# Expert layer of a four-layer transformer kernel: the two DRAM sums of the scattered additions replaced by one

**Profile.** One profiled execution on the slowest core, in us unless ns is written; L12 is line 12 of the kernel. 1 busy time (PEld: TensorE's weight loads), 2 busy tenths in 40 slices (PEclk: granted clock), 3 DMA queues, 4 the chain that ended last, 5 costly groups with the idle time before them and its releaser, 6 DMA issues.

```text
span 1409.1 us, 24377 instructions
## 1 busy us (share of the span) xinstructions
PE 1138.9 (81%) x7838; PEld 665.5 (47%) x7838; DVE 852.7 (61%) x3205; ACT 544.6 (39%) x1004; POOL 642.9 (46%) x680
## 2 busy tenths in 40 slices
PE   3487997997897998898898878852699989999970
PEld 2143753653653653653653633621365556666640
DVE  7877865965965965864873863435354555555542
ACT  2432354354354354345346246231133333333330
POOL 2111543753753753744644654656143444544440
PEclk9578998999999999999999999986799999999995
DMA  8816537836836836835934933976999999888869
GB/s 315 211 37 144 171 112 166 294 111 141 318 110 143 319 107 132 307 100 126 312 103 112 288 107 136 357 279 234 362 291 252 245 244 222 153 150 147 145 97 357
DMA packets 137667, 280.30 MB, mean 199 GB/s; under 512 B 15165, under 2 KB 50693, under 8 KB 137162
## 3 DMA queue, kind: packets, MB, share of 16 engines
q1 hardware_dynamic: 74170, 120.97, 28.8%
q10 hardware_dynamic: 44304, 115.09, 24.3%
q0 software_dynamic: 19072, 42.68, 15.6%
HBM read 174.75 MB, written 117.32 MB: 207 GB/s over the span
## 4 chain that ended last, share of the span: by engine, by line
PE 39%; DVE 22%; DMA 15%; issue 10%; ACT 7%; POOL 4%; ACTq 2%; SPq 1%; DVEq 0%; POOLq 0%
PE bank L1768 9%; DMA acc_dram<-y,index 8%; PE bank L1799 5%; DVE probs L1233 4%; PE bank L1031 4%; PE bank L979 4%; ACT probs L682 2%; PE bank L942 2%; PE bank L1751 2%; PE bank L945 2%; DVE shared L1328 2%; DVE shared L1322 2%; PE bank L1003 2%; PE bank L1140 2%; DMA q_stack<-m_dram 2%
## 5 line engine op out<-in xcount | busy, mean ns | idle before, releaser
L552 POOL TENSOR_TENSOR chunks<-chunks 128x512 f16<-128x512 f32 (+1 forms) x192 | 192.5, 1031 | 75.6 <-ACT chunks L706 75.5
L1768 PE MATMUL bank<-ring,xT 128*128 x1140 | 220.7, 331 | 2.1 <-issue 2.1
L1233 DVE CUSTOM_DVE_ANT_0 probs<-bank,mask_q 128x256 f16<-128x256 f32 x512 | 189.2, 419 | 27.3 <-issue 24.9
L1693 POOL DMA_INDIRECT acc_dram<-y,index x95 | 148.8, 1567 | 29.0 <-issue 28.5
L682 ACT ACTIVATE probs<-bank 128x1024 f32<-128x1024 f32 x128 | 128.4, 1027 | 74.1 <-PE bank L945 65.7
L1768 PEld LDWEIGHTS bank<-ring,xT 128*128 128x128 f16 x1140 | 108.0, 98 | 79.2 <-issue 36.4
L923 PE MATMUL bank<-k_stack,q_stack 65*128 65x256 f16 x512 | 107.7, 295 | 34.8 <-DVE row_max L1233 25.0
L1799 PE MATMUL bank<-ring,hT 128*128 x475 | 119.2, 382 | 0.5 <-DVE hT L1924 0.5
L942 PE MATMUL bank<-mask_k,ident 128*128 128x512 f16 x256 | 101.3, 396 | 18.1 <-DMA q_stack<-m_dram 10.1
L1692 POOL TENSOR_TENSOR last_nothing<-ones 1x1 f16<-1x1 f16 x95 | 20.8, 219 | 189.9 <-ACT y L1721 101.6
L1031 PE MATMUL bank<-late,w1t 128*128 128x256 f16 x704 | 100.1, 291 | 3.3 <-ACT late L730 3.2
(11 more groups left out here) (244 smaller groups left out, 2154.1 us busy)
## 6 DMA issues: line engine op xcount, KB each, us to landing
w_dram<-chunks ACTq DMA_DIRECT2D x66, 640.0 KB, 4.0
ring<-w_dram SPq DMA_DIRECT2D x32, 1280.0 KB, 11.0
x_rows<-xs_dram ACTq DMA_DIRECT2D x95, 264.0 KB, 3.8
chunks<-gu ACTq DMA_DIRECT2D x64, 384.0 KB, 4.8
xs_dram<-zeros_dram SPq DMA_DIRECT2D x8, 1056.0 KB, 14.1
q_stack<-q_dram SPq DMA_DIRECT2D x32, 256.0 KB, 7.3
chunks<-da ACTq DMA_DIRECT2D x32, 256.0 KB, 5.4
chunks<-db ACTq DMA_DIRECT2D x64, 128.0 KB, 5.9
```

Of the source, the lines that this page charges most:

```text
L552: ins = pool.tensor_tensor(dst, src, high, ALU.subtract)
L1233: last = dve.tensor_tensor_reduce(out=biased_scores[:, 2 * (u % 2) + r], in0=bank[:, 6 + u % 2, r * SEQ:(r + 1) * SEQ], in1=mask_q[:, qt, ...
L1693: pool.indirect_dma_start(out=acc_dram[u % 2], out_offset=bass.IndirectOffsetOnAxis(ap=index[:, u], axis=0), in_=y32[:, u % XBUFS, :], in_ ...
L1768: last = pe.matmul(bank[:, 2 + u % 2, 0:GU], xT[:, u % XBUFS, lp, ft, :], columns(slot, ft // 2, rp, ft % 2 * GU, GU), start=(ft == 0 and ...
```

**Old kernel.**

- time, median of 3 runs: 1418.13 us (1411.54 to 1418.62)
- profiled execution: its time, its span: 1410.85 us, 1409.1 us
- mean granted clock of PE in it: 0.915
- busy share of the span: PE, DVE, POOL, ACT: 81%, 61%, 46%, 39%
- first and last expert output written by ScalarE (L1721): 1010.48 us, 1364.66 us
- start of the 12th of these outputs: 1051.10 us
- last expert weight load issued, when the 16th expert is done: 1177.1 us
- start of the 43rd output: 1177.07 us
- from the last added row to the end: two sums loaded, added, stored: 1373.2 to 1409.1 us
- GpSimd's waits in the expert layer: for ScalarE's output, for an addition to land: 101.6 us (46 times), 88.1 us (40 times)

**Task.**

```python
logits = x @ router_w.T                       # 2048 tokens, 32 experts
probs = softmax(logits)
rw, sel = top_k(probs, 4)
rw = rw / sum(rw)
for e in range(32):                           # 4 expert rows per token are summed
    w_tok = sum(where(sel == e, rw, 0))
    h = silu(x @ gate_w[e].T) * (x @ up_w[e].T)
    acc = acc + w_tok[:, None] * (h @ down_w[e].T)
x = x + acc
```

**Modification.** One sum `acc_dram`, which begins as the residual, takes all additions. Two blocks of one expert never hold the same token, so an addition waits for the three blocks ahead of it only if its block is an expert's first; otherwise it waits for blocks further back alone (ScalarE's wait for block n - 4 stays). Whether a block is a first one is read on GpSimd from a table, `first_i`, that holds 16 or 0. Each of the first eight blocks waits for the three blocks ahead whatever its expert. The semaphores that count landed additions are four in place of two. Rows that hold no token are added to one of four sets of 128 spare rows, by block number. The zeroing of the second sum is left out, and the end is four DRAM to DRAM copies of the sum to the output, of 1 MB each.

```diff
--- before.py
+++ after.py
@@ -94,7 +94,7 @@
     padbias_dram = dram("padbias_dram", (BATCH, SEQ), F16)
 
 
-    acc_dram = [dram(f"acc_dram{i}", (TOKENS + P, DM), F32) for i in range(2)]
+    acc_dram = dram("acc_dram", (TOKENS + 4 * P, DM), F32)
     zeros_dram = dram("zeros_dram", (P, ROWW), F32)
 
     ctxT_dram = dram("ctxT_dram", (BATCH, P, 2 * FT * SEQ), F16)
@@ -469,7 +469,7 @@
                 store_keys_queries(d)
             if back:
                 sp_wait(s["xn_ready"], b * 6 + 6)
-                sp.dma_start(rows(acc_dram[0][0:TOKENS], b), res[:]).then_inc(s["x3_stored"], 16)
+                sp.dma_start(rows(acc_dram[0:TOKENS], b), res[:]).then_inc(s["x3_stored"], 16)
             if d_too:
                 sp_wait(s["b_ready"], c * UNITS_B + UNITS_B)
                 stack_keys_queries(d)
@@ -482,8 +482,6 @@
                 sp.dma_start(pick(xs_dram.rearrange("(q e c) w -> q c e w", q=BATCH, c=CAP)[:, 0:BS], b),
                              zeros_dram.unsqueeze(1).to_broadcast([P, EXPERTS // BATCH, ROWW])
                              ).then_inc(s["zeros_out"], 16)
-                sp.dma_start(rows(acc_dram[1][0:TOKENS], b),
-                             zeros_dram[:, 0:DM].unsqueeze(1).to_broadcast([P, TT, DM])).then_inc(s["zeros_out"], 16)
 
 
         for i in (0, 1):
@@ -517,11 +515,11 @@
         for i in (3, 4):
             sp.dma_start(raw[i], split[i][0]).then_inc(s["last_loaded"], 16)
         sp.wait_ge(s["zeros_stored"], 16 * (FT + 1))
-        for array in acc_dram:
-            sp.dma_start(array[TOKENS:], zeros_dram[:, 0:DM]).then_inc(s["zeros_out"], 16)
+        sp.dma_start(acc_dram[TOKENS:].rearrange("(n p) d -> p n d", p=P),
+                     zeros_dram[:, 0:DM].unsqueeze(1).to_broadcast([P, 4, DM])).then_inc(s["zeros_out"], 16)
         all_steps(step)
         sp.wait_ge(s["x3_stored"], BATCH * 16)
-        sp.wait_ge(s["zeros_out"], (2 * BATCH + 2) * 16)
+        sp.wait_ge(s["zeros_out"], (BATCH + 1) * 16)
         for u in range(2):
             sp.wait_ge(chunk_stored[u], 16 * (EXPERTS + 1))
         sp.wait_ge(s["xn_stored"], BATCH * TT * TOPK * 16)
@@ -653,7 +651,7 @@
         for tt in range(TT):
             scatter_rows(BATCH - 1, tt)
         pool.wait_ge(s["x3_stored"], BATCH * 16)
-        pool.wait_ge(s["zeros_out"], (2 * BATCH + 2) * 16)
+        pool.wait_ge(s["zeros_out"], (BATCH + 1) * 16)
         experts.gpsimd(pool)
 
     @block.scalar
@@ -859,7 +857,7 @@
         all_steps(step)
         for u in range(2):
             store_chunk(CHUNKS - 2 + u, u)
-        act.wait_ge(s["zeros_out"], (2 * BATCH + 2) * 16)
+        act.wait_ge(s["zeros_out"], (BATCH + 1) * 16)
         act.wait_ge(s["xn_stored"], BATCH * TT * TOPK * 16)
         experts.scalar(act)
 
@@ -1569,7 +1567,9 @@
     row_i = t("row_i", [P, 1], I32)
     block_f = t("block_f", [P, NTAB], F32)
     row_f = t("row_f", [P, 1], F32)
-    idle_row = t("idle_row", [P, 2], F32)
+    idle_i = t("idle_i", [P, NTAB], I32)
+    idle_f = t("idle_f", [P, NTAB], F32)
+    taken = t("taken", [P, NTAB], F32)
     rows_after = t("rows_after", [P, 1], F32)
     up_to = t("up_to", [EXPERTS, EXPERTS], F16)
     count_f = t("count_f", [EXPERTS, 1], F32)
@@ -1593,6 +1593,7 @@
     idle = t("idle", [P, NTAB], F32)
     place_i = t("place_i", [P, NTAB], I32)
     slot_i = t("slot_i", [P, NTAB], I32)
+    first_i = t("first_i", [P, NTAB], I32)
     freed_i = t("freed_i", [P, EXPERTS], I32)
 
     x = t("x_rows", [P, XBUFS, ROWW], F32)
@@ -1612,16 +1613,11 @@
 
     names = ("iotas tri_made counted blocks_ready based summed tables_ready route_step weights_ready x_turned "
              "xT_ready gate_ready silu_done h_ready h_hi h_lo h_turned hT_ready y_ready y_out matched meta_done "
-             "out_stored held summed_up").split()
+             "out_stored held").split()
     s = {n: sem("e_" + n) for n in names}
     x_loaded = [sem(f"e_x_loaded{u}") for u in range(XBUFS)]
     ring_loaded = [sem(f"e_ring_loaded{i}") for i in range(4)]
-    acc_done = [sem(f"e_acc_done{i}") for i in range(2)]
-    acc_loaded = [sem(f"e_acc_loaded{i}") for i in range(TILES // 2)]
-
-    sums = [ring[:, 3 + 4 * i:7 + 4 * i].rearrange("p r h s n -> p (r h s n)").bitcast(F32)[:, 0:TILES * DM].rearrange(
-        "p (t d) -> p t d", d=DM) for i in range(2)]
-
+    acc_done = [sem(f"e_acc_done{i}") for i in range(XBUFS)]
     def every_block(step):
 
         for n in range(NBLK):
@@ -1629,9 +1625,8 @@
 
     def added(eng, n, back):
 
-
         if n >= back:
-            eng.wait_ge(acc_done[n % 2], ((n - back) // 2 + 1) * 16)
+            eng.wait_ge(acc_done[(n - back) % XBUFS], ((n - back) // XBUFS + 1) * 16)
 
     def loads(n, u):
 
@@ -1664,18 +1659,21 @@
             relay(sp, e - 1)
         relay(sp, EXPERTS - 1)
         sp.wait_ge(s["y_ready"], NBLK + Y_READY)
-        for i in range(2):
-            sp.wait_ge(acc_done[i], 16 * ((NBLK + 1 - i) // 2))
-        for pair in range(TILES // 2):
-            for i in range(2):
-                sp.dma_start(sums[i][:, 2 * pair:2 * pair + 2], acc_dram[i][2 * pair * P:2 * (pair + 1) * P].rearrange(
-                    "(t p) d -> p t d", p=P)).then_inc(acc_loaded[pair], 16)
-        sp.wait_ge(s["out_stored"], 16 * TILES // 2)
+        for i in range(XBUFS):
+            sp.wait_ge(acc_done[i], 16 * ((NBLK + XBUFS - 1 - i) // XBUFS))
+
+        for i in range(4):
+            part = slice(i * TOKENS // 4, (i + 1) * TOKENS // 4)
+            sp.dma_start(out_d[part].rearrange("(p t) d -> p (t d)", t=TILES),
+                         acc_dram[part].rearrange("(p t) d -> p (t d)", t=TILES)).then_inc(s["out_stored"], 16)
+        sp.wait_ge(s["out_stored"], 16 * 4)
 
     def gpsimd_first(pool):
         pool.memset(up_to[:], 1.0).then_inc(s["iotas"], 1)
         pool.iota(block_i[:], pattern=[[1, NTAB]], base=0, channel_multiplier=0).then_inc(s["iotas"], 1)
         pool.iota(row_i[:], pattern=[[0, 1]], base=0, channel_multiplier=1).then_inc(s["iotas"], 1)
+
+        pool.iota(idle_i[:], pattern=[[0, NTAB // 4], [P, 4]], base=TOKENS, channel_multiplier=1).then_inc(s["iotas"], 1)
         pool.wait_ge(s["iotas"], 1)
 
         pool.affine_select(out=up_to[:], in_=up_to[:], compare_op=ALU.is_ge, fill=0.0, base=0,
@@ -1688,12 +1686,20 @@
             if n > 0:
                 pool.wait_ge(s["held"], n)
 
-            added(pool, n, 2)
+
+            if n < 2 * XBUFS:
+                for back in range(1, min(n, XBUFS - 1) + 1):
+                    added(pool, n, back)
+            else:
+                first = pool.value_load(first_i[0:1, n:n + 1], min_val=0, max_val=16)
+                for back in range(1, XBUFS):
+                    pool.wait_ge(acc_done[(n - back) % XBUFS], first + (n - back) // XBUFS * 16)
             pool.tensor_tensor(pool_nothing[:], ones16[0:1, 0:1], ones16[0:1, 0:1], ALU.add).then_inc(s["held"], 1)
-            pool.indirect_dma_start(out=acc_dram[u % 2], out_offset=bass.IndirectOffsetOnAxis(
+            pool.indirect_dma_start(out=acc_dram, out_offset=bass.IndirectOffsetOnAxis(
                 ap=index[:, u], axis=0), in_=y32[:, u % XBUFS, :], in_offset=None,
-                compute_op=ALU.add).then_inc(acc_done[u % 2], 16)
-
+                compute_op=ALU.add).then_inc(acc_done[u % XBUFS], 16)
+
+        pool.wait_ge(s["tables_ready"], 1)
         every_block(lambda n, u, *_: add_rows(n, u))
 
     def scalar(act):
@@ -1735,10 +1741,6 @@
             load_x(n + XBUFS, n)
         gate(0, 0)
         every_block(step)
-        for pair in range(TILES // 2):
-            act.wait_ge(s["summed_up"], pair + 1)
-            act.dma_start(out_d[2 * pair * P:2 * (pair + 1) * P].rearrange("(t p) d -> p t d", p=P),
-                          sums[0][:, 2 * pair:2 * pair + 2]).then_inc(s["out_stored"], 16)
 
     def tensor(pe):
         def turn(n, u):
@@ -1843,11 +1845,10 @@
 
         dve.memset(match[:, 0, 0:1], 0.0).then_inc(s["y_ready"], Y_READY)
         dve.memset(match[:, 0, 1:2], 0.0).then_inc(s["y_out"], Y_OUT)
-        dve.wait_ge(s["iotas"], 3)
+        dve.wait_ge(s["iotas"], 4)
         dve.tensor_copy(block_f[:], block_i[:])
         chained(dve.tensor_copy(row_f[:], row_i[:]))
-        dve.tensor_scalar(idle_row[:, 0:1], row_f[:], -1.0, -float(TOKENS), ALU.mult, ALU.add)
-        dve.tensor_scalar(idle_row[:, 1:2], row_f[:], float(TOKENS), None, ALU.add)
+        dve.tensor_copy(idle_f[:], idle_i[:])
         dve.tensor_scalar(rows_after[:], row_f[:], -1.0, float(BS - 1), ALU.mult, ALU.add)
 
         dve.wait_ge(s["counted"], 1)
@@ -1877,6 +1878,8 @@
         dve.tensor_tensor(first_f[:], block_f[:], first, ALU.subtract)
         chained(dve.tensor_scalar(eid_f[:], ended, float(EXPERTS - 1), None, ALU.min))
         dve.tensor_scalar(behind[:], first_f[:], float(BS), None, ALU.mult)
+
+        dve.tensor_scalar(first_i[:], first_f[:], 0.0, 16.0, ALU.is_equal, ALU.mult)
```

(13 more changed lines are left out.)

**Effect.** New time over old: 1.0099, so slower.

The kernel after took 1429.24 us (median of 8 runs, 1423.55 to 1435.30), the kernel before 1415.72 us beside it (8 runs, 1411.54 to 1420.59). The ratio is 1.0099, 95% interval 1.0072 to 1.0126: slower by 1%, 13.5 us.

What follows compares the result with a forecast made beforehand. PE was taken to pace the expert blocks in the calm part, additions into the sum early on. Terms: 19 + 10 - 19 - 1 = +9 us, +12 with PE's low clock, giving 1430 us, range 1402 to 1460.

Steps and rivals of the forecast that it cites:

- The first eight blocks, one in flight: Start of the expert layer: eight additions one at a time take 58 us, so ScalarE's twelfth output comes 19 us later.
- The other blocks: Rest of the expert layer: each expert's first block costs an addition's flight and restart, 3.8 us a block against 3.6; +10 us.
- The clock: PE in the expert layer: stalled, it may fall to the low clock, raising the sum from +9 to +12 us.
- The end: After the expert layer: one 4.2 MB copy, 17 us with start and landing, replaces the last 36 us; -19 us.
- The zeroing: Zeroing of the sums: half of it goes, mostly hidden; -1 us.
- The strongest case on the other side: Early additions: a lone one flies in 5.1 us throughout, eight take 47 us, 1404 us; faster by over 0.5% given 0.25.

**Why the forecast of a small loss held, and which of its terms were off.**

The forecast was 1430 us, slower, from a loss in the expert layer and a smaller gain at the end; measured were 1429.24 us and a ratio of 1.0099 (1.0072 to 1.0126). The main cause of the loss is the waits between additions (each adds one block's 128 rows to the sum in DRAM): with one sum, the additions of the first eight blocks and of each expert's first block start only when those ahead have landed. From ScalarE's first output of the layer to its last the kernel took 389.9 us, before it was 356.9 us, and with four sums, no wait for the blocks ahead and all else in the loop kept, it was 343.1 us.

1. **The first eight blocks, one in flight.** Forecast: eight additions in 58 us, each in flight alone and with 0.8 us on GpSimd until the next starts, and ScalarE's 12th output 19 us later, as with four output buffers it waits for the eighth addition. Measured: the eighth landed 60.4 us after the first had started (1023.27 to 1083.67 us), and the 12th output came 21.4 us later, relative to the first. The flights were more uneven than the four of 8.2 and four of 6.2 us assumed: start to start 9.8, 6.8 and 11.1 us while weights were still being loaded, then 5.8 to 6.1 us, and 8.9 us in flight for the eighth, during which three more started, 1.9 us apart. The two longest fell where the DMA engines moved 380 and 347 GB/s, the short ones where they moved 100 to 107; that the weight loads stretch them was not tested by itself. Undone for the three blocks among them that begin no expert, the layer took 14.4 us less (375.5 us) and the kernel the time of before (ratio 1.0006, 0.9984 to 1.0028). Put alone into the kernel before, the same order cost 18.1 us at the 12th output and 16.9 us at the last: a delay here is hardly made up, as PE has little slack later (before, it was busy 165.6 of the layer's last 167.9 us).

2. **The other blocks.** Forecast: +10 us. Measured: 33.0 - 21.4 = +11.6 us, 3.2 of them up to the 49th output and 8.4 behind it (two traces of the same layer differed by 1.9 us, so the 3.2 are weak). The sum came close with a wrong working, so this agreement is in part luck. The forecast took a mean expert of 2.6 blocks, one at flight plus restart (5.9 us) and the others at 2.5 us each, 3.8 us a block against PE's 3.6. But the additions of blocks that continue an expert were 1.9 us apart (1074.74, 1076.61 us); with that figure the same mean gives (5.9 + 1.6 x 1.9) / 2.6 = 3.4 us a block, under PE's 3.65 (343.1 us for 94 steps with four sums), and so no loss. In the trace the time goes where short experts follow each other. In this input blocks 47 to 65, counted from 0, belong to ten experts of one to three blocks, and from the addition of block 47 to that of block 66 79.9 us pass (1239.18 to 1319.03 us), 4.2 us a block. The outputs' delay against before grew from 24.1 us at the 56th to 33.0 us at the 81st and stayed there: the last expert has seven blocks, and the 15 blocks behind it hold no token and wait for nothing new. With the waits gone (four sums) the part behind the 49th output took 167.3 us, against 176.2 us with one sum and 167.9 us before; no run changed the short experts by themselves.

3. **The clock.** The forecast added 3 us for a PE that stalls and falls to the low clock, the term that had least behind it. PE did fall: after the stall of 7.5 us at ScalarE's 12th output, five matmuls that take 1.08 us at the high level took 2.13 us, and the four other groups of that block in the chain of waits lost 0.31 to 0.63 us each, 2.7 us in all. That is a part of the 33.0 us and not a term on top of them. Over the whole layer PE was busy 356.5 us with 2597 matmuls at a mean granted clock of 0.97, before 345.3 us with 2596 at 0.99: by these figures the low clock added, as an estimate, 11.2 us to PE's work. How much of that delayed an output, and how much lay where PE would have waited anyway, was not separated. With four sums and no waits for the blocks ahead it was 341.3 us at 1.00.

4. **The end.** Forecast: -19 us. Measured: 22.0 us from the last output to the end against 41.7 us, -19.8 us (21.96 - 41.72); with the new end alone in the kernel before, 20.6 us and a ratio of 0.9883 (0.9839 to 0.9927). The copy runs at 269 GB/s, start and landing included, not at the 350 GB/s of loads and stores together that the forecast took, but the allowance for start and landing covered that: 17 us were forecast from the last landed addition to the end, 15.6 measured.

5. **The zeroing.** Forecast: -1 us. It can't be seen: in three executions each, with and without it, the layer's first output came at 1012.5 and 1012.1 us in the mean, with single executions up to 16.0 us apart.

The strongest case on the other side was that a lone addition would land in 5.1 us throughout, so that eight would take 47 us, little would be lost and the time would be 1404 us. Later in the start it nearly did (5.8 us from start to start), but the first and third, beside the weight loads, took 9.8 and 11.1 us.

The Trainium skill ("DMA: Bandwidth & Descriptors", Anatomy of one DMA — SWDGE (gpsimd) path) gives a GpSimd DMA about 2.0 us plus its bytes over 436 GB/s. For the 262 KB of one addition that is, as an estimate from that page, 2.6 us. The trace does not agree: it has 5.2 us (median) from the start of the instruction, of which GpSimd's own 1.56 us are a part, and the trace decides. The same page of the Trainium skill (Rules for kernel authors) says that an accumulating DMA reads its destination and writes it later, and must wait for an earlier one that touches the same bytes, as a write that lands in between is lost. No run here shows such a loss; it is the reason why the waits can go only where the rows differ.

**What to carry to other kernels.**

Count how many operations an order of waits lets fly together, at its worst stretch, and compare flight plus restart with the pace of the engine that sets the end: here 5.9 us against 3.65 us, with one in flight. Where the price depends on the data, take the worst run of cases as deep as the buffers, and not the mean case: 3.4 us a block in the mean hid a stretch at 4.2 us. A start-up case written with constants deserves the same care as the steady state; three needless waits in the first eight blocks cost 14.4 us in the layer, a little more than the 13.2 us that the shorter end left unpaid. When two traces differ, cut them at events of the stage in question before any part is given to the change, as executions of the same code can differ by more than the effect elsewhere.

**What the runs showed of the hardware that was not expected.**

- One addition of 128 rows of 2 KB takes 4.5 to 7.5 us late in the layer and up to 10.3 us beside weight loads, also when it is alone in flight.
- A copy of 4.2 MB from DRAM to DRAM, bytes counted once, ran at 269 GB/s with the DMA engines 0.79 to 0.80 busy; it needed 15.6 us with nothing else running.
- With four sums an addition started every 3.7 us and took 7.8 us to land in the median (4.7 to 10.1), so two or three were in flight; with the DMA engines busy all the time (share 1.00 from 1060 to 1160 us), PE lost nothing: 99.94 of 100 us busy at the granted clock of 1.00.
